# An mLSTM attention block: late queries and early keys through a state of scaled keys and values

### What does this kernel compute?

```python
def _mlstm_cell(q, k, v, igate_w, igate_b, fgate_w, fgate_b, ln_scale):
    ...
    log_f = jax.nn.log_sigmoid(fg)
    cs = jnp.cumsum(log_f, axis=1)
    fg_mat = cs[:, :, None] - cs[:, None, :]
    mask = jnp.tril(jnp.ones((Slen, Slen), dtype=bool))
    log_fg_mat = jnp.where(mask, fg_mat, -jnp.inf)
    log_D = log_fg_mat + ig[:, None, :]
    max_log_D = jnp.max(log_D, axis=-1, keepdims=True)
    D_mat = jnp.exp(log_D - max_log_D)
    qk = jnp.einsum('hsd,htd->hst', qh, kh) / np.sqrt(DH)
    C = qk * D_mat
    normalizer = jnp.maximum(jnp.abs(C.sum(axis=-1, keepdims=True)), jnp.exp(-max_log_D))
    h = jnp.einsum('hst,htd->hsd', C / (normalizer + EPS), vh)
    ...

x = x + jnp.tanh(g_xattn[0]) * _L0_xattn_ref(_layernorm(x, axis=-1), ctx_1024, ctx_1024, ...)
x = x + jnp.tanh(g_ffn[0]) * _L0_ffn_ref(_layernorm(x, axis=-1), ...)
```

### Which lines change?

The block of late queries and early keys is no longer computed position by position. For each batch GpSimd scales the early keys by a factor per key and head (`weighted_keys`); TensorE multiplies them with the early values into a state of 32 x 33 per head and spreads a factor per late query over the 32 rows of its head (`keys_and_factors`); VectorE masks the state to the own head and scales the late queries (`late_factors`); TensorE adds scaled late queries times state into the bank of the head products. The factors are computed once, split into three bf16 parts on GpSimd, written to DRAM and read back per batch. ScalarE keeps a float32 copy of the late queries of each batch while it loads. With two blocks of 128 per head left, the exponents of a head pair fill one bank, as do its scores: one mask product, one exponential and one multiplication per pair.

```diff
@@ constants (GpSimd, at the start)
+            spread = sb("spread", [3 * HPC, P], BF16, early)
+            own = sb("own", [P, HPC * VW], F32, early)
+            kd = sb("kd", [P, 2, NH, DH], F32, early)
+            st = sb("st", [P, C, HPC * VW], F32, early)
+            qd = sb("qd", [P, C, P], F32, early)
             order.then(nc.gpsimd.affine_select(out=causal[:], in_=causal[:], compare_op=ALU.is_ge, fill=MASKED,
-                                               base=0, pattern=[[1, P]], channel_multiplier=-1))
+                                               base=0, pattern=[[0, 4], [1, P]], channel_multiplier=-1))
+            order.then(nc.gpsimd.memset(spread[:], 1.0))
+            order.then(nc.gpsimd.memset(own[:], 1.0))
+            for dst, step, inner in ((spread[:].rearrange("p (g d) -> p g d", g=HPC), 3, DH),
+                                     (own[:].rearrange("p (g e) -> p g e", g=HPC), DH, VW)):
+                order.then(nc.gpsimd.affine_select(out=dst, in_=dst, compare_op=ALU.is_ge, fill=0.0, base=0,
+                                                   pattern=[[-step, HPC], [0, inner]], channel_multiplier=1))
+                order.then(nc.gpsimd.affine_select(out=dst, in_=dst, compare_op=ALU.is_ge, fill=0.0, base=step - 1,
+                                                   pattern=[[step, HPC], [0, inner]], channel_multiplier=-1))
@@ the factors through DRAM (GpSimd, SyncE)
+            pool.wait_ge(f_ready, 1)
+            order.then(nc.gpsimd.tensor_copy(f_p[:, 0], f_h))
+            order.then(nc.gpsimd.tensor_tensor(f_r, f_h, f_p[:, 0], ALU.subtract))
+            order.then(nc.gpsimd.tensor_copy(f_p[:, 1], f_r))
+            nc.gpsimd.tensor_tensor(f_p[:, 2], f_r, f_p[:, 1], ALU.subtract).then_inc(f_split, 1)
...
+            def load_factors(b, u):
+                sp.dma_start(f_rows[:, u], fd.rearrange("n a q -> (n a) q")[at(3 * NH * b, 3 * NH)].rearrange(
+                    "(c r) q -> r c q", c=C)).then_inc(f_in[u], 16)
...
             def load_heads(b, u, i):
-                sp.wait_ge(s_ready, NH * (b - 1))
+                sp.wait_ge(s_ready, NH // 2 * (b - 1))
                 load_qk(b, u)
                 load_gates(b, u)
+                load_factors(b, u)
...
                 load_gates(b, b)
+            sp.wait_ge(f_split, 1)
+            sp.dma_start(fd, f_p).then_inc(f_out, 16)
+            sp.wait_ge(f_out, 16)
+            for b in range(2):
+                load_factors(b, b)
@@ scaled keys (GpSimd, per batch)
+            def weighted_keys(b, slot):
+                wait_from(pool, state_done, b - 1)
+                nc.gpsimd.tensor_tensor(kd[:, slot].unsqueeze(1), v_ext[:, at(TPB * b), :, 0:DH],
+                                        ea[:, at(NH * b, NH)].unsqueeze(1).unsqueeze(3).broadcast_to([P, 1, NH, DH]),
+                                        ALU.mult).then_inc(kd_ready, 1)
+
+            pool.wait_ge(en_tok, 1)
+            for b in range(3):
+                weighted_keys(b, b % 2)
...
             def finish(b, u, i):
+                if within(b, -1, B):
+                    weighted_keys(b + 1, 1 - u)
                 if within(b, 2, B):
                     scale(b - 2, u)
                     residual(b - 2, u)
@@ ScalarE, while loading; the factors; the exponential
                 act.wait_ge(q_tr, b + 1)
+                nc.scalar.activation(q_late[:, at(q_tile(b))].rearrange("p o (c s) -> p (o c) s", c=C),
+                                     ps[:, p, :].rearrange("p (c s) -> p c s", c=C)[:, :, P:S], ACT.Copy)
                 nc.scalar.activation(split[:, u % 4, 0, 0], ps[:, p], ACT.Copy).then_inc(hi_ready, 1)
...
+            act.wait_ge(marks_ready, 1)
+            nc.scalar.activation(f_h, am32[:, 0, P:S], ACT.Exp, bias=lf[:, P - 1:P]).then_inc(f_ready, 1)
+            nc.scalar.activation(ea_h, am32[:, 1, 0:P], ACT.Exp, bias=am32[:, 0, P - 1:P])
...
-                nc.scalar.activation(decay[:, q], ps[:, 2 * q:2 * q + 2, 0:3 * P], ACT.Exp).then_inc(decay_ready, 1)
+                nc.scalar.activation(decay[:, q], ps[:, q], ACT.Exp).then_inc(decay_ready, 1)
@@ VectorE
-            def mix(n, pair, j):
-                q = pair % 2
-                if j == 0:
-                    dve.wait_ge(decay_ready, n + 1)
-                    wait_from(dve, h_ready, n - 3)
-                dve.wait_ge(s_ready, 2 * n + j + 1)
-                nc.vector.scalar_tensor_tensor(cmat[:, pair, j], ps[:, 4 + j, 0:3 * P], QK_SCALE, decay[:, q, j],
+            def mix(n, pair):
+                dve.wait_ge(decay_ready, n + 1)
+                wait_from(dve, h_ready, n - 3)
+                dve.wait_ge(s_ready, n + 1)
+                nc.vector.scalar_tensor_tensor(cmat[:, pair], ps[:, 4 + pair % 2], QK_SCALE, decay[:, pair % 2],
                                                ALU.mult, ALU.mult).then_inc(c_ready, 1)
+
+            def late_factors(b):
+                dve.wait_ge(state_done, b + 1)
+                nc.vector.tensor_tensor(st[:], ps[:, 2, 0:C * HPC * VW].rearrange("p (c n) -> p c n", c=C),
+                                        own[:].unsqueeze(1).broadcast_to([P, C, HPC * VW]), ALU.mult)
+                nc.vector.tensor_tensor(qd[:].rearrange("p c q -> p (c q)").unsqueeze(1), q_late[:, at(q_tile(b))],
+                                        ps[:, 3, 0:C * P].unsqueeze(1), ALU.mult).then_inc(late_ready, 1)
@@ TensorE
                 for j in range(2):
                     h = 2 * pair + j
-                    bank = ps[:, 2 * q + j]
-                    nc.tensor.matmul(bank[:, 0:S], a_rows[:, u, h, 0:P], m_rows[:, u, h, :], start=True, stop=False,
-                                     skip_group_check=True)
-                    nc.tensor.matmul(bank[:, S:S + P], a_rows[:, u, h, P:S], m_rows[:, u, h, P:S], start=False,
-                                     stop=False, skip_group_check=True)
-                    for k in (0, 2):
-                        last = nc.tensor.matmul(bank[:, P * k:P * (k + 1)], ident_b[:], causal[:], start=False,
-                                                stop=True, skip_group_check=True)
-                last.then_inc(arg_ready, 1)
+                    for t in range(TPB):
+                        nc.tensor.matmul(ps[:, q, S * j + P * t:S * j + P * (t + 1)], a_rows[:, u, h, P * t:P * (t + 1)],
+                                         m_rows[:, u, h, P * t:P * (t + 1)], start=j == 0 and t == 0, stop=False,
+                                         skip_group_check=True)
+                nc.tensor.matmul(ps[:, q], ident_b[:], causal[:].rearrange("p k s -> p (k s)"), start=False, stop=True,
+                                 skip_group_check=True).then_inc(arg_ready, 1)
...
-                    wait_from(pe, c_ready, 2 * n - 1 + j)
-                    nc.tensor.matmul(ps[:, 4 + j, 0:S], ks[:, u, h, 0:P], qs[:, u, h, :], start=True, stop=True)
-                    nc.tensor.matmul(ps[:, 4 + j, S:S + P], ks[:, u, h, P:S], qs[:, u, h, P:S], start=True,
-                                     stop=True).then_inc(s_ready, 1)
+                    for t in range(TPB):
+                        last = nc.tensor.matmul(ps[:, 4 + pair % 2, S * j + P * t:S * j + P * (t + 1)],
+                                                ks[:, u, h, P * t:P * (t + 1)], qs[:, u, h, P * t:P * (t + 1)],
+                                                start=True, stop=True)
+                last.then_inc(s_ready, 1)
+
+            def keys_and_factors(b, u, turn):
+                pe.wait_ge(kd_ready, b + 1)
+                for c in range(C):
+                    nc.tensor.matmul(ps[:, 2, HPC * VW * c:HPC * VW * (c + 1)],
+                                     kd[:, u, HPC * c:HPC * (c + 1)].rearrange("p h d -> p (h d)"),
+                                     v_flat[:, at(NH * VW * TPB * b + HPC * VW * c, HPC * VW)], start=True, stop=True)
+                pe.wait_ge(f_in[u], 16 * (turn + 1))
+                nc.tensor.matmul(ps[:, 3, 0:C * P], spread[:], f_rows[:, u].rearrange("p c q -> p (c q)"), start=True,
+                                 stop=True).then_inc(state_done, 1)
...
-                    for t, blocks in ((0, ((0, 0),)), (1, ((1, 0), (2, 1)))):
-                        for k, (block, kt) in enumerate(blocks):
-                            last = nc.tensor.matmul(
-                                bank[:, t, h % (NH // 2), :], cmat[:, pair, j, P * block:P * (block + 1)],
-                                v_flat[:, at(NH * VW * TPB * b + (NH * VW * kt + VW * h), CW)],
-                                start=k == 0, stop=k == len(blocks) - 1)
+                    for t in range(TPB):
+                        last = nc.tensor.matmul(bank[:, t, h % (NH // 2), :],
+                                                cmat[:, pair, S * j + P * t:S * j + P * (t + 1)],
+                                                v_flat[:, at(NH * VW * TPB * b + (NH * VW * t + VW * h), CW)],
```

(78 more changed lines are left out.)

1 line of the change is left out of this document (removed).

### Where does the old version spend its time?

The page is one execution under the profiler, slowest core; times in us unless marked ns, Lnnn a source line. Parts: engine busy times, 40 slices in busy tenths (PEclk is TensorE's granted clock), DMA queues, the critical chain, the costliest instruction groups (busy, mean ns, idle before and its releaser), DMA issues.

```text
span 672.5 us, 17589 instructions
## 1 busy us (share of the span) xinstructions
PE 600.4 (89%) x5110; PEld 459.8 (68%) x5111; DVE 380.0 (57%) x876; ACT 311.9 (46%) x508; POOL 299.5 (45%) x349
## 2 busy tenths in 40 slices
PE   0585599999999988989999799999999999999991
PEld 0574498999999867778887365566556556556551
DVE  5877569877777767877767333333333333333330
ACT  0466245666656543355555244444444444444440
POOL 8400014666676740578775034344334334334432
PEclk9977599999999689999999799999999999999996
DMA  7898657997677132599999488888888888888872
GB/s 225 258 330 251 169 164 202 221 217 189 179 203 188 32 79 48 148 272 283 298 302 290 74 142 144 134 138 136 137 137 136 137 132 141 135 135 139 138 112 39
DMA packets 249330, 114.87 MB, mean 171 GB/s; under 512 B 165056, under 2 KB 242496, under 8 KB 249296
## 3 DMA queue, kind: packets, MB, share of 16 engines
q1 hardware_dynamic: 197424, 74.89, 50.7%
q0 software_dynamic: 13344, 18.36, 16.2%
q10 hardware_dynamic: 38528, 21.18, 10.8%
HBM read 36.30 MB, written 41.77 MB: 116 GB/s over the span
## 4 chain that ended last, share of the span: by engine, by line
PE 73%; DVE 9%; DMA 8%; issue 3%; ACT 3%; POOL 1%; DVEq 0%; POOLq 0%; SPq 0%; ACTq 0%
PE ps L1391 25%; PE ps L1399 12%; PE ps L1303 12%; PE ps L1367 9%; PE ps L1379 5%; DMA out_dram<-y,slot_meta 4%; PE ps L1286 2%; PE ps L1277 2%; PE ps L1272 2%; PE ps L1236 2%; DMA xs<-in_x_dram 1%; DMA qk_split<-split 1%; DVE hid L1124 1%; DVE cmat L906 1%; PE ps L1274 1%
## 5 line engine op out<-in xcount | busy, mean ns | idle before, releaser
L1391 PE MATMUL ps<-w,slot_xt 128*128 x852 | 197.7, 382 | 4.7 <-DVE w L964 4.7
L597 POOL DMA_INDIRECT out_dram<-y,slot_meta x71 | 110.0, 1549 | 193.4 <-DMA out_dram<-y,slot_meta 145.2
L1391 PEld LDWEIGHTS ps<-w,slot_xt 128*128 128x128 f16 x852 | 83.9, 98 | 91.8 <-issue 7.6
L1124 DVE TENSOR_TENSOR hid<-act_g,ps 128x512 f32<-128x512 f32 x103 | 70.7, 687 | 131.8 <-PE ps L1391 130.0
L1399 PE MATMUL ps<-w,stage 128*128 x852 | 105.9, 275 | 3.5 <-DMA stage<-stage 3.5
L1399 PEld LDWEIGHTS ps<-w,stage 128*128 128x128 f16 x852 | 83.7, 98 | 29.1 <-issue 4.5
L1303 PE MATMUL ps<-v_ext,cmat 128*128 128x46 f32 (+1 forms) x768 | 98.0, 290 | 0.4 <-DVE hbuf L933 0.4
L769 ACT ACTIVATE stage<-hid 128x512 f16<-128x512 f32 x71 | 44.7, 630 | 107.5 <-DVE hid L1124 107.5
L1303 PEld LDWEIGHTS ps<-v_ext,cmat 128*128 128x128 f32 x768 | 92.9, 196 | 0.5 <-issue 0.4
L1367 PE MATMUL ps<-xt,shared_pieces 128*128 128x256 f16 x768 | 92.0, 278 | 0.0
L582 POOL DMA_INDIRECT slots<-xr,slot_i x64 | 70.7, 1104 | 46.8 <-DVE xr L1065 27.6
(11 more groups left out here) (184 smaller groups left out, 736.8 us busy)
## 6 DMA issues: line engine op xcount, KB each, us to landing
stage<-in_L_ffn_ew_dram SPq DMA_DIRECT2D x22, 512.0 KB, 4.7
slots<-pad_row ACTq DMA_DIRECT2D x15, 680.0 KB, 3.7
qk_split<-split ACTq DMA_DIRECT2D x16, 512.0 KB, 4.4
qs<-qk_split SPq DMA_DIRECT2D x48, 128.0 KB
ks<-qk_split SPq DMA_DIRECT2D x48, 128.0 KB
xs<-in_x_dram SPq DMA_DIRECT2D x16, 256.0 KB, 3.8
c_raw<-in_ctx_dram SPq DMA_DIRECT2D x16, 256.0 KB, 5.5
out_dram<-y SPq DMA_DIRECT2D x16, 256.0 KB, 3.5
```

Source lines behind the costliest of these rows:

```text
L597: nc.gpsimd.indirect_dma_start(out=out, out_offset=bass.IndirectOffsetOnAxis(ap=slot_meta[:, u, E:E + 1], axis=0), in_=y[:, u % 2], in_off ...
L1124: nc.vector.tensor_tensor(hid[:], act_g[:], ps[:, 2 + p], ALU.mult).then_inc(hid_ready, 1)
L1391: last = nc.tensor.matmul(ps[:, 2 * m + p], x_t[:, D * a + P * c:D * a + P * (c + 1)], w, start=k == 0, stop=k == len(terms) - 1)
```

### How long did it take before?

| | before |
|---|---|
| median of 3 runs | 671.28 us (670.55 to 673.16) |
| profiled execution, its own time | 674.23 us |
| span of the profile | 672.5 us |
| mean granted TensorE clock | 0.956 of full speed |
| PE busy (matmul) | 600.4 us, 89% |
| DVE busy | 380.0 us, 57% |
| ACT busy | 311.9 us, 46% |
| POOL busy | 299.5 us, 45% |
| chain that ended last, by engine | PE 73%, DVE 9%, DMA 8%, issue 3%, ACT 3%, POOL 1% |

### Did it help?

The edit cost 3.6% of the run time.

| | before | after |
|---|---|---|
| median | 670.91 us (669.24 to 673.16) | 703.24 us (693.4 to 712.32) |
| profiled execution, its own time | 674.23 us | 712.32 us |
| span of the profile | 672.5 us | 710.5 us |
| mean granted TensorE clock | 0.956 | 0.872 |
| PE busy | 600.4 us, 89% | 636.6 us, 90% |

The kernel became slower: the ratio is 1.0365, with a 95% interval of 1.0289 to 1.044.

What follows compares the result with a forecast made beforehand. The prediction took GpSimd to become the bound at about 8.55 us a batch: 9 us gained over some 14 batches, perhaps 3 more in the first two, against 6 us of costs ahead, giving 665.5 us, range 654 to 676.

Steps and rivals of the forecast that it cites:

- TensorE's batch at 7.8 us: Attention: TensorE alone would need about 7.8 us per batch against 9.20 before, saving 22 us over 16 batches, not all expected.
- the products that came back: TensorE, per batch: two float32 state products, two float32 late-query products and one spreading product, estimated at 1.0 to 1.5 us.
- GpSimd as the new bound at 8.55 us a batch: Attention: GpSimd's loop, 7.91 us without two of its three waits, plus 0.65 for scaled keys, sets about 8.55 us.
- the 0.65 forecast: GpSimd, per batch: scaling the early keys, 256 elements a partition, adds about 0.65 us.
- a gain of 0.65 us a batch: Attention: with GpSimd as the bound, 0.65 us saved over some 14 batches, 9 us.
- 6 us of costs ahead of the attention: Ahead of attention: longer GpSimd constants, sixteen extra ScalarE late-query copies, factors' DRAM round trip; together 6 us lost.
- VectorE lighter and off the path: VectorE: gets less work and does not set the time; no size given.
- The way to the other side that was named: Copies and constants lie fully on the loading path and GpSimd's loop does not shorten: near 677 us; no own chance.

### Why was the prediction wrong?

The forecast was 665.5 us, faster by under 1%; the kernel took 703.24 us.

**The main cause is TensorE's clock.** With the change TensorE asks for its data sooner than the other engines and the DMA bring it, and in the traced execution it waited, once the attention ran, 1.88 us for the transfer of the gate rows, from which the exponents are computed, and 1.57 us for the transfer that turns rows of x for the routing logits. Behind each wait the granted clock went from 1.00 to 0.50, of its two levels from 2.4 to 1.2 GHz, and stayed there for some 82 and 51 us with TensorE busy all the while; a batch then took 14.67 us where GpSimd, the slowest engine at the full clock, would let it go in 8.39. By these two batch times the 78 to 123 us that the four executions spent at the half clock beyond the kernel before are worth 33 to 53 us, and without them all four come to 659 to 661 us, an estimate. That one wait can be enough was shown on the kernel before: one added wait of 2.41 us took it from 673.8 to 770.5 us, with all four executions within 3.5 us of each other and 200 us at 0.50 in the traced one. That the new stream can hold the clock was shown by moving 15 transfers of 680 KB, which write padding, out of the attention: it then ran 70 us at 1.00 with 8.36 us a batch, and two of four executions took 665 us; the other two, 686 and 691 us, had a lower mean clock. Whether every such loss starts with a wait stays open: two of 24 executions of the kernel before took 736 and 737 us at a mean clock of 0.872 with no wait added, and neither was traced.

The Trainium skill's page "TensorE: Matmul & The Clock Gate", section "HAM oscillation — how this bites in real kernels", tells of a loop whose waits for DMA make the clock fall again and again. The trace agrees in the fall. In its section "Seeing it yourself" the page warns that the gate has been seen stuck at a quarter of the clock for 50 us and more; here it stood at the half level for 82 us in the kernel after and for over 200 us in the kernel before with the added wait.

Point by point:

- TensorE's batch at 7.8 us: near, at the full clock. With the fills moved, a batch of 8.36 us held 8.00 us of work for TensorE, where it took 9.20 us before; the products that came back took 1.44 us a batch in the kernel after (0.61 + 0.21 + 2 x 0.31), for the 1.0 to 1.5 forecast. But all prices came from rows at a clock of 1.00, and the sum took that clock as given for the whole attention.
- GpSimd as the new bound at 8.55 us a batch: right at the full clock, 8.39 us measured, with the scaled keys at 0.61 us for the 0.65 forecast. **The step that failed is what follows from it.** "So GpSimd becomes the bound" was counted as a gain of 0.65 us a batch, as if being held up cost TensorE nothing but the wait, and the transfers that feed each batch had no term. The kernel before had TensorE as the slowest engine, with no wait over 0.8 us once the attention ran; the change took that away. The waits that came were for two transfers, and behind them batches took 14.67 us.
- 6 us of costs ahead of the attention (constants, copies of the late queries, the trip of the factors through DRAM): not there. The first exponent product starts at 75.68 us, before at 75.97 us.
- VectorE lighter and off the path: lighter it is, 369.6 against 380.0 us. In the early batches, where it also converts weight pieces, TensorE waited for it for 0.76 us in the traced execution, as it did before; in the runs with the fills moved it waited 1.16 to 2.18 us for it, and the clock fell behind those waits.
- The way to the other side that was named, 677 us through loading costs, was not the one that came.

One explanation fell on the way: that the shorter stream is too thin to get the clock back. At the half clock the old stream stayed even longer than the new one, and issuing the mask product of each pair twice, 512 more columns, did not bring it back within 76 us either. Still, with those columns nine of eleven executions kept the mean clock at 0.949 to 0.961, with a ratio to before of 0.9918 (0.9885 to 0.9952). Whether that is because TensorE then outruns its suppliers by less, or because its stream is denser, stays open. So does what, beside its length, makes a wait costly: one of 1.86 us did no harm in an execution where one of 1.16 us was followed by 60 us at 0.50, and at the end of the attention, where only head products are left, the clock fell behind 0.35 us (before) and 0.57 us (after). And a kernel with the change and without any long wait was not reached, so that the 660 us are an estimate.

### What carries over to other kernels?

If an engine whose clock can fall behind a wait is made faster than its suppliers, its waits are not free: price the waits that will be new, not only the work that goes, and look at which engine or transfer comes next by how little. Read the clock line of the page before the busy times; a busy TensorE at half the clock looks like a full one. When a faster stream has to wait for bursts of background transfers, move or thin out the bursts together with the change, and time both.

### What did the runs show of the hardware?

The clock took one of two levels in the stretches shown, 1.00 or 0.50. Once low it could stay low for long although TensorE was busy without a gap: 82 us and 51 us in the kernel after, over 200 us in the kernel before with the added wait; with the fills moved it was back after some 3 us. The Trainium skill's page "TensorE: Matmul & The Clock Gate", section "What's actually happening", has the same two levels, and says that busy work brings the clock back; the stretches of 200, 80, 76 and 60 us, busy throughout and at 0.50, differ, and there the measurement decides.

In the kernel after both returns came at the same point of a batch, at 198.0 and 262.7 us, right behind the state products, the spreading product, the exponents and the logits, the longest run of matmuls without head products. The timeline of TensorE around the first (state products, mask product ahead of the return, mask product behind it):

```profile
195.52 1.20 PE L1365 MATMUL ps<-v_ext,kd 128*128 x4
...
197.37 0.62 PE L1348 MATMUL ps<-causal,ident_b 128*128 128x512 bf16 x1
...
199.33 0.38 PE L1348 MATMUL ps<-causal,ident_b 128*128 128x512 bf16 x1
```

The five returns within the attention in the traces of the four variants of the kernel after came at this point too: with the fills moved at 130 us, with a wait added to that at 193 us, with the mask product twice at 226 us, and with the keys on VectorE at 108 and 153 us (at 108 us there were no logits yet). In the kernel before with the added wait there was none until the attention was over and the products of the shared expert began.
